# Copying delta and delta*u to the partitions one channel half at a time

**Trace summary.** The page is one execution under the profiler, slowest core; times in us unless marked ns, Lnnn a source line. Parts: engine busy times, 40 slices in busy tenths (PEclk is TensorE's granted clock), DMA queues, the critical chain, the costliest instruction groups (busy, mean ns, idle before and its releaser), DMA issues.

```text
span 370.1 us, 5591 instructions
## 1 busy us (share of the span) xinstructions
PE 321.7 (87%) x1732; PEld 220.1 (59%) x1732; DVE 285.1 (77%) x405; ACT 254.1 (69%) x541; POOL 276.0 (75%) x212
## 2 busy tenths in 40 slices
PE   1839699459879999788999999999999999999996
PEld 1524233237667657345664667778777766786765
DVE  1182969989998967999989859899897869994230
ACT  2398997987655996987747786675495687653341
POOL 0108999999999999599877999999999455440201
PEclk9988789959999999999999999999999999999999
DMA  7259746964873622018524430455130113000000
GB/s 240 100 150 229 307 115 150 311 262 105 193 141 78 149 66 57 0 26 199 109 66 108 105 83 0 115 121 107 29 73 15 29 30 86 30 15 3 28 2 14
DMA packets 33438, 37.44 MB, mean 101 GB/s; under 512 B 3288, under 2 KB 31896, under 8 KB 32640
## 3 DMA queue, kind: packets, MB, share of 16 engines
q1 hardware_dynamic: 33120, 36.81, 38.2%
q10 hardware_dynamic: 288, 0.26, 0.2%
HBM read 18.97 MB, written 1.31 MB: 55 GB/s over the span
## 4 chain that ended last, share of the span: by engine, by line
PE 60%; POOL 19%; issue 7%; DVE 6%; ACT 3%; DMA 3%; SPq 1%; POOLq 0%; ACTq 0%; DVEq 0%
PE gen L700 13%; PE gen L695 12%; POOL ring L1172 10%; PE gen L731 9%; PE gen L720 7%; PE yps L649 5%; PE hp L700 3%; POOL ring L1185 3%; PE gen L612 2%; PE gen L711 2%; DMA hid<-in_proj_t 2%; POOL val L513 2%; POOL val L517 2%; PE hp L731 1%; PE yps L644 1%
## 5 line engine op out<-in xcount | busy, mean ns | idle before, releaser
L1172 POOL TENSOR_TENSOR ring<-spread,bcrep 128x1024 f32<-128x1024 f32 (+2 forms) x72 | 151.4, 2119 | 5.1 <-DMA spread<-val 5.1
L846 ACT ACTIVATE hp<-spread,par 128x256 f32<-128x256 f32 (+2 forms) x288 | 115.3, 442 | 21.2 <-DVE ring L985 15.5
L978 DVE TENSOR_TENSOR_SCAN hp<-hp,ring 128x1024 f32<-128x1024 f32 (+2 forms) x52 | 101.9, 1960 | 2.0 <-ACT hp L846 1.2
L700 PE MATMUL gen<-w,xnt 128*128 128x352 f32 x216 | 71.6, 470 | 5.5 <-DVE th L1042 2.4
L700 PEld LDWEIGHTS gen<-w,xnt 128*128 128x128 f32 x216 | 38.4, 190 | 30.8 <-DVE th L1042 6.3
L1192 POOL TENSOR_TENSOR hid<-th,upc 128x352 f32<-128x352 f32 (+1 forms) x25 | 26.2, 1054 | 39.0 <-ACT th L891 13.8
L985 DVE TENSOR_TENSOR ring<-hp,bcrep 128x1024 f32<-128x1024 f32 (+1 forms) x52 | 54.7, 1051 | 0.7
L978 DVE TENSOR_TENSOR_SCAN ring<-hp,ring 128x1024 f32<-128x1024 f32 x20 | 45.7, 2283 | 8.9 <-ACT hp L846 8.5
L1185 POOL TENSOR_TENSOR ring<-ring,bcrep 128x1024 f32<-128x1024 f32 x20 | 47.0, 2357 | 1.0 <-DVE ring L978 1.0
L612 PE MATMUL gen<-ctxt,hid 128*128 128x512 f32 (+1 forms) x72 | 33.8, 631 | 11.8 <-DVE hid L1108 8.2
L893 ACT ACTIVATE th<-gen 128x352 f32<-128x352 f32 (+1 forms) x42 | 21.4, 509 | 22.8 <-PE gen L700 13.2
(11 more groups left out here) (120 smaller groups left out, 419.9 us busy)
## 6 DMA issues: line engine op xcount, KB each, us to landing
spread<-val SPq DMA_DIRECT2D x112, 128.0 KB, 2.4
bcrep<-bc_rows SPq DMA_DIRECT2D x32, 256.0 KB, 6.6
w<-w_t SPq DMA_DIRECT2D x3, 1408.0 KB, 8.9
spread<-val SPq DMA_DIRECT2D x32, 64.0 KB, 2.0
xs<-x SPq DMA_DIRECT2D x2, 512.0 KB, 7.4
wg<-w_gate_t SPq DMA_DIRECT2D x1, 1024.0 KB, 5.3
wu<-w_up_t SPq DMA_DIRECT2D x1, 1024.0 KB, 7.2
wd<-w_down_t SPq DMA_DIRECT2D x1, 1024.0 KB, 9.4
```

The costliest lines, as they stand in the source:

```text
L700: last = nc.tensor.matmul(ps[:, 0:EC], tokens(p)[:, k, i * P:(i + 1) * P], w[:, k, EC * c:EC * (c + 1)], start=(k == 0), stop=(k == KX - 1))
L846: ins = nc.scalar.activation(states(hp[k % 2][:], p, n)[:, m, :], spread[:, g, 0, h, 0:n], ACT.Exp, scale=aneg[:, a:a + 1])
L978: nc.vector.tensor_tensor_scan(by_b if c_on_pool(k) else tile, tile, by_b, 0.0, ALU.mult, ALU.add)\
L1172: ins = nc.gpsimd.tensor_tensor(to, spread[:, g, 1, h, 0:n].unsqueeze(1).to_broadcast([P, NM, n]), rows_bc(p, 0), ALU.mult)
```

**Old kernel.**

| | before |
|---|---|
| time, median of 3 (us) | 373.0 (372.55 to 373.54) |
| the profiled execution (us) | 371.93 |
| its span (us) | 370.1 |
| mean granted TensorE clock | 0.963 |
| busy: TensorE matmul | 321.7 us, 87% |
| busy: VectorE | 285.1 us, 77% |
| busy: GpSimd | 276.0 us, 75% |
| busy: ScalarE | 254.1 us, 69% |
| the chain that ended last | PE 60%, POOL 19%, issue 7%, DVE 6%, ACT 3%, DMA 3% |
| spread<-val, 128 KB, x112 | 2.4 us from issue to landing |
| spread<-val, 64 KB, x32 (the two half-length passes) | 2.0 us |
| bcrep<-bc_rows, 256 KB, x32 | 6.6 us |

**Task.**

```python
# one scan layer: d_inner 256, d_state 16
x = silu(conv(ctx @ in_proj_w.T) + conv_b)
dt_low, Bm, Cm = split(x @ x_proj_w.T)
dt = softplus(dt_low @ dt_proj_w.T + dt_proj_b)
state = state * exp(dt[..., None] * A) + (dt * x)[..., None] * B_t   # each step of L = 256
y = einsum('bdn,bn->bd', state, C_t)
...
x = x + xattn0(ctx, ln(x)); x = x + ffn0(ln(x))
x = x + xattn1(ctx, ln(x)); x = x + moe(ln(x))
```

**Patch.** Each copy of `fill` takes one channel half: 8 sets of four copies in a pass in place of 4, first those of half 0, then those of half 1. A set of half `h` waits for the block of the same `h` and `g` of the pass before, and each half and group has a semaphore of its own.

```diff
-        spread_in = [sem(f"spread_in{g}") for g in range(NG)]
+        spread_in = [[sem(f"spread_in_{h}{g}") for g in range(NG)] for h in range(HV)]
...
-            def fill(p, g):
+            def fill(p, h, g):
                 b = batch(p)
                 if p >= 1:
-                    k = BP * (p - 1) + NG + g
+                    k = BP * (p - 1) + NG * h + g
                     sync.wait_ge(decayed, k + 1)
                     sync.wait_ge(weighted, k + 1)
                 for i in range(NM):
                     first, at = scan_len(p) - step_of(p), L * (b % 2) + begin(p)
-                    sync.dma_start(spread[GC * i:GC * (i + 1), g, :, :, first:scan_len(p)],
-                                   val[GC * g:GC * (g + 1), :, :, at:at + step_of(p)]).then_inc(spread_in[g], 16)
+                    sync.dma_start(spread[GC * i:GC * (i + 1), g, :, h, first:scan_len(p)],
+                                   val[GC * g:GC * (g + 1), :, h, at:at + step_of(p)]).then_inc(spread_in[h][g], 16)
...
-                for g in range(NG):
-                    fill(p, g)
+                for h in range(HV):
+                    for g in range(NG):
+                        fill(p, h, g)
...
                         for g in range(NG):
-                            act.wait_ge(spread_in[g], 16 * NM * (b - 1))
+                            for h in range(HV):
+                                act.wait_ge(spread_in[h][g], 16 * NM * (b - 1))
...
-                    act.wait_ge(spread_in[g], 16 * NM * (p + 1))
+                    act.wait_ge(spread_in[h][g], 16 * NM * (p + 1))
...
-                pool.wait_ge(spread_in[g], 16 * NM * (p + 1))
+                pool.wait_ge(spread_in[h][g], 16 * NM * (p + 1))
```

**Forecast.** Bound by waits mostly on GpSimd until 107 us, then TensorE: 4 to 5 us of stall reach TensorE, less later slack and 0.7 us at the start, +2.8 us, 375.8 us; 8 times in 10 between 372.5 and 378.6.

**Outcome.** Slower: a run takes 4.6% more time than it did.

The changed kernel takes 388.86 us (median of 4, 386.55 to 390.45) against 372.77 us (median of 4, 371.94 to 373.54): 1.0455 of the time before, 95% interval 1.0404 to 1.0505. The profiled executions have spans of 385.5 and 370.1 us, so 15.4 us are to be found.

A forecast was written before the change was run, and what follows sets the result against it.

The forecast's parts named there:

- one stall of ScalarE in pass 1: Second pass: ScalarE, overwriting the copies' source once all have landed, stalls 7.3 us, of which 1.75 us was idle time anyway.
- One harmful place: The harm was placed in the second pass, where 16 copies become 32; 4 to 5 us reach TensorE.
- 4 to 5 us of it reach TensorE: From ScalarE's stall in the second pass through decay, scan and GpSimd to TensorE's release at 107.22 us: 4 to 5 us.
- The smaller copy holds SyncE nearly as long: SyncE's issue of each copy: 128 KB holds it 602 ns, and half the bytes were taken as 0.6 us.
- 32 copies at 0.6 us: the last of pass 1 issued at 75.9 us: SyncE's queue in the second pass: the last of 32 copies is issued at 75.9 us and lands at 78.
- The later halves come just in time for GpSimd: Blocks on GpSimd: four copies a block take 2.4 us, about GpSimd's pace, so later halves cause no delay.
- Slack later takes a part back: After TensorE's release: later slack takes back a part of the 4 to 5 us; no separate size given.
- An earlier start, 0.7 us: First block of a pass: it still needs four copies, now half the bytes, so starts at most 0.7 us earlier.

**Why the prediction was wrong.**

The kernel went from 372.77 to 388.86 us, where 375.8 was forecast. The main cause of these 16 us is that SyncE issues copies one at a time, 0.60 us each and 0.64 us apart, whatever they carry: 16 more in each of the first two of the nine passes over the scans (0 and 1) held its queue 10.1 and 12.1 us longer, and what stands behind them, or waits for the last of them, came that much later. It is shown by the kernel before with 144 copies of 128 bytes added, which took 393.48 us against 370.81. Where there is room behind the copies they cost nothing: with the half copies left in passes 2, 3, 6, 7 and 8 alone, 80 more than before, the time was that of before (ratio 0.999, 0.9951 to 1.0028).

- *The harm was put down to one stall of ScalarE in pass 1, as it waits to write over the tile that the copies read, and all else behind the copies was put at nothing.* This is the step that failed. In SyncE's queue the copies of passes 0 and 1 are followed by weights, the store of the next B and C rows and their loads, and these came late as well. In the changed kernel the first block of pass 1 waited 5.97 us on GpSimd for copies that stood behind the late loads. With the copies halved in every pass but pass 1 it waited 7.4 us, and GpSimd's product that releases TensorE, at 105.9 us before, came 6.6 us late; with whole copies in pass 0, and ScalarE's write sent to another tile, the first block of pass 2 came 7.0 us late for the same reason. Half copies in one of the two passes cost 6 to 7 us at that product; in both they cost 9.0, since the waits overlap.
- *One harmful place.* There were two, and the second was put at nothing. Passes 4 and 5 share a source, and their 64 copies took SyncE from 173.23 to 220.3 us; ScalarE's next write over the source waited 4.70 us for the last. This cost 6.0 to 6.4 us: the stretch around it, 68.3 us before, took 74.3, and with the write sent to another tile 68.3 again. It is the stall that was foreseen for pass 1, in another pass.
- *ScalarE stalls before it overwrites the copies' source in pass 1, and 4 to 5 us of it reach TensorE.* It did stall, for 6.21 us where 7.3 was forecast, wrote at 81.73 us in place of 70.57, and GpSimd waited 2.82 us for it. But this was not the cost by itself: with that write sent to another tile the passes 0 and 1 still cost 9.3 us in place of 9.0.
- *The smaller copy holds SyncE nearly as long.* Right: 597 ns for 64 KB, 602 for 128 KB. Of the landing, the Trainium skill, "SBUF — State Buffer", section "The DMA setup-cost knee", says that a transfer pays about 2 us that don't scale with its bytes; the traces agree, with landings of 2.4 us for 128 KB (the 2.3 of the forecast is the median over both sizes), 2.0 for 64 KB and 1.7 for 128 bytes.
- *32 copies at 0.6 us: the last of pass 1 issued at 75.9 us.* Too small. 16 copies took 10.43 us before, which is 0.65 us each with the gaps, and 32 took 22.48 us, 0.70 each; they also started 1.1 us late. The last landed at 81.6 us where 78 was forecast.
- *The later halves come just in time for GpSimd.* They did: it waited once for copies, at the first block of pass 1, as told above.
- *Slack later takes a part back.* It took nothing: the delay of 9.0 us at 115 us was 9.0 at 190, and that of 15.4 at 240 was 15.4 at the end, as the chain of waits from there runs mostly on TensorE.
- *An earlier start, 0.7 us.* The first block did start earlier, by 1.3 us (28.9 against 30.2 us), and GpSimd had delta\*u for pass 1 at 55.1 in place of 56.5. It was lost at once, as SyncE was still loading rows until 57.6.

So the direction and the kind of cause, a queue held twice as long, were right, and the size, +2.8 us forecast against 16 measured, was not: one wait with slack around it was priced, where the whole queue was late and a second place lost as well.

**What to carry to other kernels.**

Count transfers by the queue that issues them: here each costs 0.64 us of that queue, from 128 bytes to 128 KB, so splitting one pays only if the queue has time to spare before the next thing in it, or behind it, is needed. To price more issues, list all that stands behind them in program order (stores, loads, weights) and all that waits for the last one (reuse of a source), and not only the consumer that the split is for. Where an additional wait is seen, take it away on the chip before it is called the cost: a second way as long may lie behind it.

**What the runs showed of the hardware.**

- A copy of 4 bytes on each of 32 partitions holds SyncE 591 ns, one of 1 KB pieces with 128 KB in all 602 ns; loads of 256 KB from memory hold it 451 ns. The time to issue doesn't follow the bytes.
- Each half-size copy more adds 16 small packets: those under 512 bytes went from 3,288 to 5,592, which is 144 x 16 more. The Trainium skill, "DMA: Bandwidth & Descriptors", section "Why a DMA increments its semaphore by 16 and not by 1", says that each engine taking part ends with a descriptor that counts the semaphore up by one; the packets agree.
- A store of 32 to 64 KB that is issued behind 3 to 4.2 MB of weight loads on the same queue lands after 9.1 to 13 us; where no such loads stand ahead, in the later passes, the loads that wait for it follow 1.9 us after its issue.
- TensorE's granted clock moved with the delay. TensorE sat idle for 10.15 us up to 86.9 us (7.79 us up to 77.7 before), and the clock granted from 81.5 to 92 us was 0.50, the lower of its two levels, 1.2 and 2.4 GHz (0.50 from 74.5 to 81.5 us before). The 20 matmuls behind GpSimd's product took 6.23 us at a mean of 0.73 in place of 4.58 at 1.00, but the 32 of the next such group took 7.19 us at 1.00 in place of 8.87 at 0.81, so there nothing is lost in sum. Ahead of the product the clock was also 0.50 from 71 to 74.5 us, after 4.10 us of idle time up to 68.9, and 32 matmuls took 3.50 us in place of 1.93 at 1.00; GpSimd's wait of 1.18 us for VectorE comes behind them. How much of the 9.0 us this makes was not measured by itself.
